# Perceiver block on one core: expert rows held as weights, their result turned through HBM, and the first batch of keys started behind that

## Chip, cores and metric

The kernel runs on one core of a Trainium2 chip. The metric is device time in microseconds (us) of one execution; lower is better. Before the change the median of three runs is 1183.1 us (1182.77 to 1184.92).

## What is computed

The input `x` (8 batches of 64 rows of 512) goes through six residual stages; `ctx_1024` (8 x 1601 rows of 512) is attended to in the first and the fourth. The change lies in the third (experts) and in the beginning of the fourth (cross attention), and in the normalisation between them.

```python
def _L0_ffn_ref(x, controller, f1, f2, bias):          # third stage, NE, ES, ESZ = 16, 4, 64
    grouped = x.reshape(x.shape[:-2] + (-1, ne, d))    # 32 groups of 16 rows
    logits = jnp.einsum('...btd,des->...btes', grouped, controller) + tie
    perm = (logits == jnp.max(logits, axis=-3, keepdims=True)).astype(x.dtype)
    sel = jnp.einsum('...btd,...btes->...besd', grouped, perm)
    inner = jax.nn.relu(jnp.einsum('...besd,desf->...besf', sel, f1) + bias)
    inter = jnp.einsum('...besf,esfd->...besd', inner, f2)
    out = jnp.einsum('...besd,...btes->...btd', inter, perm)

def _L1_xattn_ref(x, y, Wq, Wk, Wv, Wp, bp):           # fourth stage
    q, k, v = x @ Wq.T, y @ Wk.T, y @ Wv.T             # 16 heads of 32, y: 1601 rows a batch
    attn = softmax(SCALE * q k^T); out = attn v
    return out @ Wp.T + bp
```

For each of 64 experts (16 x 4) every group of 16 rows sends its row with the highest logit (`sel`, 32 rows an expert) through a 512-64-512 network, and the result goes back to that row.

## The kernel before

All engines run hand-written instruction lists that meet by semaphores. Up to the fourth stage, PSUM work goes through a ring of four banks (`SB`, called `BK`): `mid_jobs` lists every job that fills a bank and which engine (`d` VectorE, `a` ScalarE) reads it out; `open_bank` makes TensorE wait until the bank's previous job is read, `filled` and `readout` name the semaphores. Below, the mid part in the order of TensorE.

1. **Choices** (L1050 to L1062). `logit`, `permt` and `permn` are made; VectorE builds four tiles of choices `permb` (128 x 512, L1445, one for each 128 rows), copies `permx`, and only then begins `sel_out` (L913), which reads out half of the banks of `sel`; ScalarE reads out the others. GpSimd makes `rows_low` (L720), the remainder of the rows after rounding: wherever a product needs full precision its operands are split in a rounded high part and a low part, and three products are added.
2. **inner** (L1075). 256 products with a block of `f1` as the weights (128 x 64) and chosen rows moving (64 columns: 32 rows for each of two experts, of which half of the output is wanted). VectorE adds the bias and clips (L1462, L1467) into a zeroed tile that has zeros where the other expert's rows stand.
3. **inter** (L1088). 256 products, a block of `f2` as the weights (128 x 64), 64 columns moving. Result: features in the partitions; `intert` collects it.
4. **intert** (L415). 64 transposes of 128x128 bring the rows into the partitions (`intern`).
5. **y3, ln3** (L1104, L415). For each of four row tiles: `combination` (four products with `permx`, 32-column weights and 512 moving), add to `X`, layer normalisation on VectorE and ScalarE, transposes, split into `norm_high` and `norm3_low` (L837, L845).
6. **q4** (L431). The queries: `three_passes`, 12 products a bank, 48 in all. Then TensorE waits for their readout.
7. **FIRST4** (L431). Keys and values of the first context batch, in four pieces of its rows (512, 512, 256, 321 rows): per job 12 products of 128x512 and a readout by ScalarE (keys) or VectorE (values). A piece needs its chunk loaded, split by ScalarE and VectorE (L1704, L1499), and the weights `Wk4`, `Wv4` split (ScalarE L1691, GpSimd L725). After it come seven `BATCH4` lists, written by `attention`, in which scores of one batch (`s`, L1202) and the outputs (`o`, L1231) alternate with the projections of the next, and `LAST4`.

`running` issues products of no use to keep TensorE occupied while it would wait. SyncE issues all loads from one queue in program order: `f2` after `y2`, `Wk4` and `Wv4` after the last `inner`, `Wq4` after the last `inter`, the chunks of the first batch after the last `intert`.

Of the kernel before, what the change touches and what calls it, by code (L numbers as in the profile page):

```python
# [12 lines left out]
P = 128  # L13
B, T, D = 8, 64, 512
NC = D // P
# [10 lines left out]
EP = E // 2  # L26
G = B * T // NE
# [138 lines left out]
FIRST4 = [("h", 0), ("q", 0)] + EARLY4 + [("g", 0)]  # L166
BATCH4 = [attention(LATE4 + EARLY4, begins=b == 0, ahead=b < B - 2) for b in range(B - 1)]
CONTROL4 = "sohgq-mbpzelRNrEUA0C"
# [79 lines left out]

def mid_jobs():
# [30 lines left out]
    add("inner", 4, "d")  # L280
    add("inter", 16, "da")
    add("intert", 16, "da")
# [11 lines left out]
def build(nc, x, ctx_, ctx_end, W0, vecs, Wk, Wv, Wr, Wo, ctrl, f1, f2, Wq4, Wk4, Wv4,  # L294
# [7 lines left out]
    with ExitStack() as es:  # L302
# [40 lines left out]
        tiecol = sb("tiecol", [E, 1])  # L343
# [5 lines left out]
        minus_round = sb("minus_round", [P, 1])  # L349

        SC = psum("SC", [P, 2048])
        SB = psum("SB", [P, 2048])
        BK = [SB[:, k * 512:(k + 1) * 512] for k in range(4)]

# [110 lines left out]
        def by_batch(v):  # L465
# [15 lines left out]
        inner = Z[:, 1, :].rearrange("p (a k) -> p a k", k=2 * G)  # L481
        sel = R3.rearrange("p a c n -> p (a c n)").rearrange("p (c e g) -> p c e g", c=NC, g=G)
        intert = view(24576, 8192, NC, G, E)
        intern = view(16384, 8192, G // 2, D)

# [5 lines left out]
        batch4 = KW + VALS  # L491
        keys = [view(u * batch4, KW, HP, HK) for u in range(2)]
        vals = [view(u * batch4 + KW, VALS, KT_N, D) for u in range(2)]
        free4 = 2 * batch4

        low = [R[:, free4 + k * 2048:free4 + (k + 1) * 2048] for k in range(2)]
        wraw = R3[:, 0], R3[:, 2]

        low_r = [float32r(f"low{k}", free4 + k * 2048) for k in range(2)]
        high_r = [float32r("high0", free4 + 4096), float32r("high1", LT_AT)]  # L500
        wlow = [float32r(f"wlow{w}", R3_AT + 2 * w * 2048).rearrange("p (c n) -> p c n", n=D) for w in range(2)]
        whigh = [float32r(f"whigh{w}", R3_AT + (2 * w + 1) * 2048).rearrange("p (c n) -> p c n", n=D) for w in range(2)]
        wq4 = view(14336, 2048, NC, D)
        wp4 = view(0, 2048, NC, D)

        wq4_low, wq4_high, norm3_low = (cols(float32r(*a)) for a in (("wq4_low", 14336), ("wq4_high", 0),
                                                                    ("norm3_low", 2048)))
        norm_high = cols(high_r[1])
# [21 lines left out]
        short_keys = view(free4 + 6144, HP * MR, HP, MR)  # L530

        short_words = view(free4 + 6144, HP * MR + T)
        sums_inv = view(free4 + 6144 + HP * MR + T, NC * T)
# [13 lines left out]
        dt = [view(a, 2048, NC, D) for a in (2048, 4096, 6144, 8192)]  # L547
        normed4 = view(10752, 3 * D, 3, D)
        on5 = view(12288, 512, 2, 256)
        v5 = R[:, free4:free4 + 4096].rearrange("p (b j n) -> p b j n", j=HP // 2, n=P)  # L550
        k5 = view(free4 + 4096, 2048, NC, B * T)
# [10 lines left out]
        wq8 = view(10240, 512).bitcast(mybir.dt.int8).rearrange("p (c n) -> p c n", n=D)  # L562
        wq32 = view(10240, 512).bitcast(mybir.dt.int32).rearrange("p (c n) -> p c n", n=D // 4)
        wqt = view(12800, 1024).bitcast(BF16).rearrange("p (c n) -> p c n", n=D)
        xqt = view(13824, 1024).bitcast(BF16).rearrange("p (c n) -> p c n", n=D)
        xq = view(14848, 2048, NT, D)
        y6 = view(16896, 2048, NT, D)
        wsrow = view(18944, 512)
        bqrow = view(19456, 512)
# [10 lines left out]
        def _(sp):  # L580
# [41 lines left out]
            inc(sp.dma_start(CW[:, :, :], natural(ctrl.rearrange("d e s -> d (e s)"))), "cw_in", 16)  # L622
            inc(sp.dma_start(tiecol[:, :], tie), "cw_in", 16)
# [1200 lines left out]
```

## Time and profile before

| what | value |
|---|---|
| median of 3 runs | 1183.1 us (1182.77 to 1184.92) |
| the profiled execution, its own time | 1185.86 us |
| its span | 1183.4 us |
| mean granted TensorE clock, of full speed | 0.987 |
| TensorE busy | 96% |
| VectorE / ScalarE / GpSimd busy | 53% / 37% / 28% |
| DMA moved | 115.73 MB, mean 98 GB/s |

The page says how long each engine was occupied and gives the chain of work that ended last, followed back from the last instruction. TensorE is occupied nearly all the time, so a stage is worth what TensorE spends in it, and any work that can be put under another wait of TensorE is free. A matmul's mean duration is longer than the distance between two of them, since they are pipelined; distances are read from the chain (us of a piece over the number of instructions in it). A plain 32-bit product is two matmul records; one of a split operand is one.

### The profile page before, as it was taken

What the parts mean: (1) busy time and instruction counts of PE and PEld (TensorE: products, weight loads), DVE (VectorE), ACT (ScalarE), POOL (GpSimd) and SP (SyncE); (2) the same over time, 40 slices, a digit from 0 to 9 for tenths busy, and PEclk for the clock granted to TensorE, in tenths of its full rate; (3) what the DMA queues carried; (4) which work ended last, traced back from release to release, by engine and by line L of the source; (5) the groups of instructions that cost most, each with busy time, mean ns of one, the idle gap of its engine ahead of it and who ended that gap; (6) DMA issues with size and microseconds to landing.
All of it is one profiled execution on the core that took longest, in us unless ns stands there. A gap on an engine that the chain in (4) does not pass through costs nothing.

```text
span 1183.4 us, 35099 instructions
## 1 busy us (share of the span) xinstructions
PE 1139.0 (96%) x16121; PEld 857.7 (72%) x16122; DVE 621.7 (53%) x979; ACT 433.0 (37%) x824; POOL 331.6 (28%) x362
## 2 busy tenths in 40 slices
PE   8988999989899999999999999999999999999896
PEld 5533454579689789788788888888888888856573
DVE  2011259554512655655655655555664565486667
ACT  1010153214233434543533533443443534435342
POOL 0000000014000243434344333424424343355412
PEclk9899999999999999999999999999999999999898
DMA  9999981243101101101100200200200111320000
GB/s 364 375 415 406 393 319 44 106 181 132 58 18 59 38 20 60 38 20 58 40 20 25 73 20 25 73 20 25 71 22 25 38 38 40 117 76 2 20 2 36
DMA packets 27619, 115.73 MB, mean 98 GB/s; under 512 B 2504, under 2 KB 3016, under 8 KB 22352
## 3 DMA queue, kind: packets, MB, share of 16 engines
q1 hardware_dynamic: 27472, 113.50, 25.9%
q8 instruction: 126, 2.06, 0.7%
q14 instruction: 21, 0.17, 0.0%
HBM read 112.44 MB, written 1.05 MB: 96 GB/s over the span
## 4 chain that ended last, share of the span: by engine, by line
PE 89%; DVE 5%; DMA 4%; issue 2%; ACT 1%; SPq 0%; DVEq 0%; ACTq 0%
PE SB L431 50%; PE SB L422 7%; PE SC L1202 6%; PE SB L1231 4%; DMA R<-in_ctx_t 3%; PE SB L1267 2%; PE SC L1011 2%; PE SC L987 1%; PE SB L987 1%; PE SB L1088 1%; PE SB L1075 1%; PE SC L1194 1%; PE SB L1250 1%; PE SB L1275 1%; PE SB L415 1%
## 5 line engine op out<-in xcount | busy, mean ns | idle before, releaser
L1715 ACT COPY R<-SB 64x512 f32<-64x512 f32 (+1 forms) x224 | 116.3, 519 | 190.9 <-PE SB L431 189.0
L431 PE MATMUL SB<-high,whigh 128*128 128x512 f32 (+2 forms) x512 | 180.4, 352 | 1.1 <-ACT Z L444 1.1
L1518 DVE TENSOR_REDUCE LN<-SC 128x64 f32<-128x768 f32 x128 | 116.6, 953 | 121.7 <-PE SC L1202 121.6
L431 PE MATMUL SB<-high,wlow 128*128 128x512 f32 (+2 forms) x512 | 178.5, 349 | 0.0
L431 PE MATMUL SB<-low,whigh 128*128 128x512 f32 (+2 forms) x512 | 177.0, 346 | 0.0
L431 PE MATMUL SB<-wlow,high 128*128 128x512 f32 (+1 forms) x416 | 165.5, 398 | 0.0
L431 PE MATMUL SB<-whigh,high 128*128 128x512 f32 (+1 forms) x416 | 164.3, 395 | 0.0
L431 PE MATMUL SB<-whigh,low 128*128 128x512 f32 (+1 forms) x416 | 164.0, 394 | 0.0
L736 POOL TENSOR_TENSOR added<-LN 128x768 f32<-128x768 f32 x32 | 58.7, 1834 | 251.1 <-ACT LN L1747 251.1
L736 POOL TENSOR_TENSOR added<-Z 128x768 f32<-128x768 f32 x32 | 58.6, 1833 | 243.8 <-ACT Z L1747 243.8
L431 PEld LDWEIGHTS SB<-high,whigh 128*128 128x128 f32 x512 | 97.0, 189 | 13.5 <-issue 1.4
L431 PEld LDWEIGHTS SB<-high,wlow 128*128 128x128 f32 x512 | 97.1, 190 | 10.9
L431 PEld LDWEIGHTS SB<-low,whigh 128*128 128x128 f32 x512 | 96.8, 189 | 10.1
L1742 ACT COPY LN<-SC 128x128 f32<-128x128 f32 x64 | 17.0, 265 | 218.7 <-PE SC L1211 218.3
L1493 DVE COPY R<-SB 128x512 f32<-128x512 f32 (+1 forms) x104 | 71.1, 685 | 47.5 <-PE SB L431 46.5
L431 PEld LDWEIGHTS SB<-wlow,high 128*128 128x128 f32 (+1 forms) x416 | 76.8, 185 | 18.0
L431 PEld LDWEIGHTS SB<-whigh,low 128*128 128x128 f32 (+1 forms) x416 | 76.5, 184 | 18.0
L431 PEld LDWEIGHTS SB<-whigh,high 128*128 128x128 f32 (+1 forms) x416 | 76.8, 185 | 16.7
L1202 PE MATMUL SC<-qb,R 32*64 32x64 f32 x6144 | 87.3, 232 | 1.4 <-issue 1.4
L1533 DVE TENSOR_TENSOR LN<-SC,LN 128x768 f32<-128x768 f32 x64 | 58.3, 953 | 49.8 <-ACT LN L1742 49.8
L1533 DVE TENSOR_TENSOR Z<-SC,LN 128x768 f32<-128x768 f32 x64 | 58.2, 951 | 42.8 <-ACT LN L1742 42.8
L1202 PEld LDWEIGHTS SC<-qb,R 32*64 32x64 f32 x6144 | 78.3, 130 | 1.6 <-issue 1.6
(234 smaller groups left out, 1852.1 us busy)
## 6 DMA issues: line engine op xcount, KB each, us to landing
R<-in_ctx_t SPq DMA_DIRECT2D x32, 1024.0 KB, 6.5
R<-in_ctx SPq DMA_DIRECT2D x8, 3072.0 KB
R<-in_ctx_t SPq DMA_DIRECT2D x16, 644.0 KB, 7.0
R<-in_f SPq DMA_DIRECT2D x4, 2048.0 KB, 15.3
R<-in_f SPq DMA_DIRECT2D x1, 8192.0 KB, 24.9
R<-in_ctx_t SPq DMA_DIRECT2D x12, 512.0 KB, 3.6
R<-in_Wk SPq DMA_DIRECT2D x3, 1024.0 KB, 9.8
R<-in_Wv SPq DMA_DIRECT2D x3, 1024.0 KB, 8.1
```

The lines of the kernel that those rows point to most:

```text
L422: last = pe.matmul(bk[:, :], lhs(k), rhs(k), start=k == 0, stop=k == NC - 1)
L431: last = pe.matmul(out_, lhs[a][:, k, :], rhs[b][:, k, :], start=n == 0, stop=n == 3 * NC - 1)
L736: inc(pool.tensor_tensor(added[:, :], p4_flat[w][0], p4_flat[w][1], ALU.add), "added4")
L987: last = pe.matmul(banks[w * T:(w + 1) * T, at + a:at + e], gt[:, k, p * P + w * T:p * P + (w + 1) * T], piece(slots[c][w], c)[:, k, a:e], ...
L1011: last = pe.matmul(banks[w * T:(w + 1) * T, out1_at], pt1[0:n, t, w * T:(w + 1) * T], cn[u][w][0:n, t, :], start=t == 0, stop=t == KT_N - 1)
L1202: last = pe.matmul(sc_half[g][64 * j:64 * j + 64, r, a * T:(a + 1) * T], keys[u][rows, x, a * P + 64 * j:a * P + 64 * j + 64], qb[rows, x, ...
L1231: last = pe.matmul(BK[3][j * HD:(j + 1) * HD, pairs * T:(pairs + 1) * T], vals[side][0:m, t, h * HD:(h + 1) * HD], probabilities, start=t ...
L1267: last = pe.matmul(bk[:, 0:at_.stop - at_.start], weight[:, k, ec * P:(ec + 1) * P], LT[:, k, at_], start=k == 0, stop=k == NC - 1)
L1493: inc(dve.tensor_copy(dst, src(BK[n])), f"read4_{n}")
L1518: inc(dve.tensor_reduce(tops[:, r * T:(r + 1) * T], sc_head[:, :, r, 0:6 * T].rearrange("p g (a q) -> p q g a", q=T), AX.XY, ALU.max), "ha ...
L1533: inc(dve.tensor_tensor(p4_half[x % 2][g], sc_half[g][:, :, 0:6 * T].rearrange("p r (a q) -> p r a q", q=T), top.unsqueeze(2).to_broadcast ...
L1715: last = act.copy(keys[nu][64 * half:64 * half + 64, pairs, first * P:first * P + full], src[:, :, 0:full])
```

## The change

- **inner** is turned round: the chosen rows (32 rows of one expert, 128 x 32) are the weights and 64 columns of `f1` move; four experts go to four column groups of the array. Still 256 products. The controller's columns are laid out in another order for it (`slot_at`), and the tie is added as a row. Two banks hold all of `inner`; 8 transposes in two banks (`innert`) bring its features into the partitions, where bias and clipping are applied.
- **inter**: 64 products, 32 rows of an expert as the weights (64 x 32), 512 columns of `f2` moving; two row groups and four column groups, two banks for each of eight steps `m`.
- **The turn through HBM**: instead of 64 transposes, each step's two banks go by one DMA (128 x 1024, 512 KB) to a scratch tensor in HBM; when all eight have landed, 32 DMAs of 16 partitions x 4 x 512 (128 KB) bring them back as `intern`, eight for each row tile. `Wq4` is loaded after the second tile.
- **First batch behind it**: the first chunk and `Wk4` are loaded after the first bank of `inner`, and the first piece's four key jobs and four value jobs stand among `c` (combination) and `t` (transposes of ln3) in FIRST4; `q` comes after them. FIRST4 takes its banks from `SC` instead of `SB`. The splits of the first chunk and of `Wv4` go to GpSimd, in pieces of 128x512.
- **Choices**: tiles 0 and 1 of `permb` on VectorE, 2 and 3 on GpSimd; `permx` after `sel_out`.
- `three_passes` goes over the four row blocks for one pair of parts before the next pair; this holds for all its products, in the batches too. The buffers' addresses change; adding `bprow` moves into FIRST4.

```diff
+    def spread_choice(eng, tt, name):
+        inc(eng.tensor_tensor(permb[:, tt, :, :], permn[:, tt, :].unsqueeze(2).to_broadcast([P, E, 8]),
+                              gmask[:, :].unsqueeze(1).to_broadcast([P, E, 8]), ALU.mult), name)
...
-                k, (a, b) = n // 3, ((0, 0), (0, 1), (1, 0))[n % 3]
+                k, (a, b) = n % NC, ((0, 0), (1, 0), (0, 1))[n // NC]
...
-FIRST4 = [("h", 0), ("q", 0)] + EARLY4 + [("g", 0)]
+FIRST4 = [K0[0], K0[1], ("c", 0), K0[2], ("c", 1), ("t", 0), K0[3], ("c", 2), ("t", 1), ("v", 0), ("c", 3), ("t", 2),
+          ("v", 1), ("t", 3), ("v", 2), ("v", 3), ("h", 1), ("q", 0)] + REST4 + [("g", 0)]
```

SyncE:

```diff
-            sp.wait_ge(*filled("inner", 3))
-            inc(sp.dma_start(wraw[0], natural(Wk4)), "wk4_in", 16)
-            inc(sp.dma_start(wraw[1], natural(Wv4)), "wv4_in", 16)
-            sp.wait_ge(*filled("inter", 15))
-            inc(sp.dma_start(wq4, natural(Wq4)), "wq4_in", 16)
...
+            sp.wait_ge(*filled("inner", 0))
+            inc(sp.dma_start(wraw[0], natural(Wk4)), "wk4_in", 16)
+            load_chunk(0, 0)
+            sp.wait_ge(*filled("inner", 1))
+            inc(sp.dma_start(wraw[1], natural(Wv4)), "wv4_in", 16)
+            for m in range(EM):
+                for r in range(2):
+                    sp.wait_ge(*readout("inter", 2 * m + r))
+                inc(sp.dma_start(scratch[:, m], inter[:, m]), "scratch_out", 16)
+            sp.wait_ge(sem("scratch_out"), 16 * EM)
+            rows = scratch.rearrange("(j a r) m s d -> r j (m s) a d", j=4, r=2)
+            for tt in range(NT):
+                for r in range(2):
+                    for j in range(4):
+                        at = r * E + j * 2 * EM
+                        inc(sp.dma_start(intern[at:at + 2 * EM, 4 * tt:4 * tt + 4, :],
+                                         rows[r, j, :, 4 * tt:4 * tt + 4]), f"intern_in{tt}", 16)
+                if tt == 1:
+                    inc(sp.dma_start(wq4, natural(Wq4)), "wq4_in", 16)
```

TensorE:

```diff
+            for i in range(2):
+                bk = open_bank(pe, "inner", i)
+                for m in range(4 * i, 4 * i + 4):
+                    if m % 2 == 0:
+                        pe.wait_ge(sem(f"f1_in{m // 2}"), 16)
+                    for r in range(2):
+                        at = (m % 4 * 2 + r) * ESZ
+                        for k in range(NC):
+                            for j in range(4):
+                                column = slot(m % 2, j, r) * ESZ
+                                last = pe.matmul(bk[32 * j:32 * j + 32, at:at + ESZ], sel[:, k, slot_at(m, j, r), :],
+                                                 f1s[m // 2][:, k, column:column + ESZ],
+                                                 start=k == 0, stop=k == NC - 1)
+                last.then_inc(filled("inner", i)[0], 1)
+            for i in range(2):
+                pe.wait_ge(*readout("inner", i))
+                transposes(pe, "innert", i, [(inner[:, m * P:(m + 1) * P], P, P) for m in range(4 * i, 4 * i + 4)])
+            running(pe, 0.6)
             pe.wait_ge(sem("f2_in"), 16)
+            for m in range(EM):
+                if m % 4 == 0:
+                    pe.wait_ge(*readout("innert", m // 4))
+                    pe.wait_ge(sem("inner_t"), m // 4 + 1)
+                bks = [open_bank(pe, "inter", 2 * m + r) for r in range(2)]
+                for j in range(4):
+                    for r in range(2):
+                        last = pe.matmul(bks[r][32 * j:32 * j + 32, :], innert[64 * r:64 * r + 64, m, j, :],
+                                         f2s[64 * r:64 * r + 64, 4 * m + j, :], start=True, stop=True)
...
             def combination(tt):
-                for i in range(4):
-                    pe.wait_ge(*readout("intert", 4 * tt + i))
+                pe.wait_ge(sem(f"intern_in{tt}"), 16 * 8)
...
+                        if steps is FIRST4 and c == 0 and (ecs[0] == 0 or kind == "v"):
+                            pe.wait_ge(sem("wlow"), 1 if kind == "k" else 2)
+                            pe.wait_ge(sem("split_first"), 1)
```

ScalarE (the readouts of `inter`) and GpSimd:

```diff
-            for w, name in enumerate(("wk4_in", "wv4_in")):
-                evacuate(act, "a", "inter", inter_dst, range(8 * w, 8 + 4 * w))
-                act.wait_ge(sem(name), 16)
-                inc(act.copy(whigh[w], wraw[w]), "whigh")
...
+            evacuate(act, "a", "inner", lambda i: (inner[:, i * 512:(i + 1) * 512], bank("inner", i)[:, :]))
+            act.wait_ge(*filled("inner", 1))
+            act.wait_ge(sem("wk4_in"), 16)
+            inc(act.copy(whigh[0], wraw[0]), "whigh")
+            evacuate(act, "a", "inter", inter_dst, range(0, 8))
+            act.wait_ge(sem("chunk_in0"), 16)
+            inc(act.copy(high_r[0], low[0]), "high")
+            evacuate(act, "a", "inter", inter_dst, range(8, 16))
...
+            pool.wait_ge(*readout("permt", 0))
+            for tt in (2, 3):
+                spread_choice(pool, tt, "permb_p")
+            pool.wait_ge(sem("whigh"), 1)
+            low_part(pool, wlow[0], wraw[0], whigh[0], "wlow")
+            pool.wait_ge(sem("high"), 1)
+            low_part(pool, cols(low_r[0]), cols(low[0]), cols(high_r[0]), "split_first")
```

TensorE after the first `inner` product, before the change (`ident,R` are the transposes of `intert`, `R,Z` a combination, `ident,LN` those of ln3):

```order
L1075 MATMUL SB<-R 64x64 x256
L864 MATMUL SC<-ident 128x128 x7
L1088 MATMUL SB<-Z,R 64x64 x256
L864 MATMUL SC<-ident 128x128 x2
L415 MATMUL SB<-ident,R 128x128 x64
L1104 MATMUL SB<-R,Z 32x512 x8
L864 MATMUL SC<-ident 128x128 x8
L415 MATMUL SB<-ident,LN 128x128 x4
```

and in the changed kernel (L450 is `three_passes`; `high_54` and `low_52` are parts of the first chunk, `whigh_58` and `wlow_56` of `Wk4`):

```order
L1141 MATMUL SB<-R 32x64 x256
L434 MATMUL SB<-ident,Z 128x128 x8
L927 MATMUL SC<-ident 128x128 x2
L1158 MATMUL SB<-R,Z 32x512 x64
L450 MATMUL SC<-high_54,whigh_58 128x512 x4
L450 MATMUL SC<-high_54,wlow_56 128x512 x4
L450 MATMUL SC<-low_52,whigh_58 128x512 x4
...
L1168 MATMUL SB<-R,Z 32x512 x4
```

Two key jobs (24 products, the second left out above since it reads like the first) now stand between the last `inter` product and the first combination, and the 64 transposes are gone.

SyncE's queue in the changed kernel, from the load of `f2` on:

```order
L656 DMA R<-in_f 128x32x512
L664 DMA R<-in_Wk 128x4x512
L661 DMA R<-in_ctx_t 128x2048
L667 DMA R<-in_Wv 128x4x512
L672 DMA inter_rows<-R 128x1024 x8
L679 DMA R<-inter_rows 16x4x512 x16
L682 DMA R<-in_Wq 128x4x512
L679 DMA R<-inter_rows 16x4x512 x16
L683 DMA Z<-in_bp 128x512
L661 DMA R<-in_ctx_t 128x2048
```

Eight writes and 32 reads are put into the one queue, between the load of `Wv4` and that of the second chunk; the load of `Wq4` stands in their middle.

GpSimd in the changed kernel, from `rows_low` on:

```order
L766 TENSOR_TENSOR rows_low<-LN,rows_high 128x512 x4
L473 TENSOR_TENSOR permb<-Z,gmask 128x512 x2
L776 TENSOR_TENSOR wlow_56<-R,whigh_58 128x512 x4
L776 TENSOR_TENSOR low_52<-R,high_54 128x512 x4
L785 CAST whigh_59<-R 128x512 x4
L776 TENSOR_TENSOR wlow_57<-R,whigh_59 128x512 x4
L748 CAST wq_high<-R 128x512 x4
L752 TENSOR_TENSOR wq_low<-R,wq_high 128x512 x4
```

The choices (`permb`), the low part of the first chunk (`low_52`) and the rounding of `Wv4` (`whigh_59`) are new on this engine; the others were there in pieces four times as large.

## Rows read from the trace of the kernel before

**Rows 1.** The page: busy time, share of the span and instructions of each engine.

```profile
PE 1139.0 (96%) x16121; PEld 857.7 (72%) x16122; DVE 621.7 (53%) x979; ACT 433.0 (37%) x824; POOL 331.6 (28%) x362
```

**Rows 2.** The chain that ended last, 238 to 386 us: start, us, what.

```profile
238.17 0.04 DVE permb L1445
238.82 4.07 DVE permb L1445 x3
...
244.28 7.33 PE SB L1062 x24
...
252.59 15.15 PE SB L1075 x512
267.74 1.76 PE SC L864 x14
269.50 7.73 PE SB L1088 x260
...
286.03 7.18 PE SB L415 x64
293.21 1.04 PE SB L1104 x8
...
294.27 0.70 DVE X L1384
...
296.56 0.66 DVE LN L804
...
309.08 11.16 PE SB L431 x48
...
321.28 63.73 PE SB L431 x319
385.01 0.21 PE SC L1194 x4
```

**Rows 3.** Windows of PE: its busy time, granted clock, DMA share, GB/s.

```profile
241.30:244.28 2.98, 0.04 (x2) 1.00 1.05 386
...
245.50:248.90 3.40, 3.40 (x9) 0.51 1.05 387
```

**Rows 4.** Groups by shape, 225 to 325 us: busy us, mean ns; then idle.

```profile
L725 POOL TENSOR_TENSOR wlow<-R,whigh 128x2048 fp32r<-128x2048 f32 x2 | 9.1, 4555 | 37.9 <-ACT whigh L1691 37.9
...
L705 POOL CAST wq_high<-R 128x2048 fp32r<-128x2048 f32 x1 | 1.9, 1894 | 1.7 <-DMA R<-in_Wq 1.7
...
L444 ACT COPY R<-SB 128x512 f32<-128x512 f32 x16 | 9.4, 586 | 28.7 <-PE SB L1088 25.3 <-PE SB L415 3.4
...
L1691 ACT CAST whigh<-R 128x2048 fp32r<-128x2048 f32 x2 | 3.8, 1902 | 0.0
...
L444 DVE COPY R<-SB 128x512 f32<-128x512 f32 x16 | 11.1, 692 | 13.3 <-PE SB L1088 10.3 <-PE SB L415 3.0
...
L1467 DVE TENSOR_SCALAR Z<-Z 128x512 f32<-128x512 f32 x4 | 1.7, 428 | 0.1
```

**Rows 5.** DMA issues: tile, operation, count, KB each, us to landing (median).

```profile
R<-in_Wk SPq DMA_DIRECT2D x1, 1024.0 KB, 5.9
...
CW<-in_controller SPq DMA_DIRECT2D x1, 128.0 KB, 2.1
```

**Rows 6.** SyncE's timeline, first and last of four issues: start, us of the issue.

```profile
87.44 0.33 SPq L590 DMA_DIRECT2D R<-in_ctx  x1
...
88.65 0.40 SPq L591 DMA_DIRECT2D R<-in_ctx_end  x1
```

**Rows 7.** PE's timeline: two neighbours with different weights in the choices' products.

```profile
239.57 0.39 PE L1062 MATMUL SB<-permb,rows_low 128*128 128x512 f32 x1
...
239.80 0.40 PE L1062 MATMUL SB<-permb,rows_high 128*128 128x512 f32 x1
```

**Rows 8.** GpSimd's timeline, around the choices: start, us, instruction.

```profile
235.39 6.34 POOL L720 TENSOR_TENSOR rows_low<-LN,rows_high 128x512 fp32r<-128x512 f32 x4 [75.69 <-ACT rows_high L1684]
```

**Rows 9.** The chain again: outputs of a head pair, with four column groups.

```profile
410.77 1.59 PE SB L1231 x104
```

More of the change, by code:

```diff
@@ L353, in build, with ring4 @@
         BK = [SB[:, k * 512:(k + 1) * 512] for k in range(4)]
+        def ring4(steps, n):
+            return SC[:, n * 512:(n + 1) * 512] if steps is FIRST4 else BK[n]
         def view(a, n, *dims):
@@ L653, in load_batch @@
             def load_batch(b):
-                for c in range(KC):
+                for c in range(b == 0, KC):
                     if c >= 2:
@@ L703, in split_weight @@
             def split_weight(pool, w, high, low, name):
-                inc(pool.tensor_copy(high, w), name)
+                for c in range(NC):
+                    last = pool.tensor_copy(high[:, c, :], w[:, c, :])
+                inc(last, name)
                 pool.wait_ge(sem(name), 1)
-                inc(pool.tensor_tensor(low, w, high.bitcast(F32), ALU.subtract), name)
+                for c in range(NC):
+                    last = pool.tensor_tensor(low[:, c, :], w[:, c, :], high[:, c, :].bitcast(F32), ALU.subtract)
+                inc(last, name)
             inc(pool.memset(causal[:, :], 0.0), "causal")
@@ L1080, in _ @@
-            running(pe, 1.6)
-            pe.wait_ge(sem("f2_in"), 16)
-            for q in range(4):
-                pe.wait_ge(*readout("inner", q))
-                for c in range(NC):
-                    bk = open_bank(pe, "inter", 4 * q + c)
-                    for j in range(8):
-                        for r in range(2):
-                            last = pe.matmul(bk[64 * r:64 * r + 64, j * 64:(j + 1) * 64],
-                                             f2s[:, 8 * q + j, c * P + 64 * r:c * P + 64 * r + 64],
-                                             inner[:, 8 * q + j, :], start=True, stop=True)
-                    last.then_inc(filled("inter", 4 * q + c)[0], 1)
@@ L1092, in _ @@
-            running(pe, 0.6)
-            all_read(pe, "inter", 16)
-            for gp in range(G // 2):
-                transposes(pe, "intert", gp, [(intert[:, c, 2 * gp:2 * gp + 2, :].rearrange("p g e -> p (g e)"), P, P)
-                                              for c in range(NC)])
+            for i in range(2):
[12 more added lines that the diff above has]
+                last.then_inc(filled("inner", i)[0], 1)
@@ L1469, in _ @@
-            evacuate(dve, "d", "inter", inter_dst)
-            evacuate(dve, "d", "intert", lambda gp: (intern[:, gp, :], bank("intert", gp)[:, :]))
-            for tt in range(NT + 1):
-                if tt < NT:
-                    norm(dve, 3, add_row("y3"), tiles=range(tt, tt + 1))
-                if tt:
-                    norm_low(dve, 3, tt - 1, norm3_low)
-            dve.wait_ge(sem("bp_in"), 16)
-            for tt in range(NT):
-                inc(dve.tensor_tensor(X[:, tt, :], X[:, tt, :], bprow, ALU.add), "xbp")
+            evacuate(dve, "d", "inner", lambda i: (inner[:, i * 512:(i + 1) * 512], bank("inner", i)[:, :]))
@@ new lines, in _ @@
+            for i in range(2):
+                dst = innert[:, 4 * i:4 * i + 4].rearrange("p m j g -> p (m j) g")
+                dve.wait_ge(*filled("innert", i))
+                dve.tensor_tensor(dst, bank("innert", i)[:, :].rearrange("p (a g) -> p a g", g=G),
+                                  fbias[:, 16 * i:16 * i + 16].unsqueeze(2).to_broadcast([P, 16, G]),
+                                  ALU.add).then_inc(readout("innert", i)[0], 1)
+                dve.wait_ge(*readout("innert", i))
+                inc(dve.tensor_scalar(dst, dst, 0.0, None, ALU.max), "inner_t")
@@ L1502, in run4 @@
                 for kind, x in steps:
-                    if kind == "v":
+                    if kind == "c":
+                        norm(dve, 3, add_row("y3"), tiles=range(x, x + 1))
+                    elif kind == "t":
+                        norm_low(dve, 3, x, norm3_low)
+                    elif kind == "v":
                         n = tile_keys(x)
@@ L1510, in run4 @@
                         split_low(x)
+                        if steps is FIRST4 and x == KC - 1:
+                            dve.wait_ge(sem("bp_in"), 16)
+                            for tt in range(NT):
+                                inc(dve.tensor_tensor(X[:, tt, :], X[:, tt, :], bprow, ALU.add), "xbp")
                     elif kind == "l":
```

211 lines of the change are left out of this document (105 added, 106 removed).

## The prediction

> **What bounds the kernel now.** The page comes first: TensorE is occupied 96% of the span [rows 1], so the question is which of its stages shrink. The chain that ended last gives the stages on the trace's clock [rows 2]: choices from 238.17, `inner` from 252.59, useless products 267.74, `inter` from 269.50, transposes from 286.03, combinations and normalisation from 293.21, queries from 309.08, FIRST4 from 321.28, first scores at 385.01. The change touches all of this and, apart from the order inside `three_passes`, nothing after it. So the sum is: when does the changed kernel reach its first scores? Next come the windows around the choices: TensorE stood idle for 3.0 us while VectorE built choices, and behind that its granted clock was 0.51, the lower of its two levels, for 3.4 us [rows 3]. Last come durations of the other engines [rows 4] and the DMA queue [rows 5, 6], which becomes part of the path.
>
> **Choices: 4.5 us less.** Four tiles take VectorE from 238.17 to 242.89, 1.18 each [rows 2], and only then does it read banks. With two tiles it begins at 240.6; eight readouts of 0.69 [rows 4] keep up with products 0.23 apart [rows 7]. GpSimd is through with `rows_low` (four in 6.34 from 235.39 [rows 8]) at 241.7. One tile there costs between a quarter of `wlow` (1.14 [rows 4]) and a `rows_low` (1.6); I take 1.3, since most of VectorE's work beside it then reads PSUM as it does beside `wlow`. The last tile is ready at 244.3, the second half of the products runs from 243.3 to 247.0 without the idle stretch and its low clock, the last readout (0.59) and the start of the next stage bring `inner` to 248.1. If VectorE blocked GpSimd and a tile took 2.6, it would be 2.6 later.
>
> **inner: 7.0 less.** Now 16.9 from its start to that of `inter`. The new products (128 rows, 32 columns, 64 moving, four column groups) have an exact likeness in the outputs of a head pair: 104 records, 52 products, in 1.59 us, 30.6 ns each [rows 9]. So 256 take 7.8. Eight transposes cost 0.11 each (7.18 for 64 [rows 2]); readout 0.69, bias about 0.69 and clipping 0.43 [rows 4] of the first bank lie on the path, the second bank's lie partly under it: 2.1. `inter` begins at 258.0.
>
> **inter: 6.4 less.** Now 16.5. A combination has the nearest form, four products of 512 in four column groups: 1.04 [rows 2]. A step `m` has eight in four column and two row groups. If the row groups run side by side, eight steps take 8.3, else 16.6; I take 8.3, as each row group has its own bank. ScalarE's queue adds stalls of the ring of banks: behind its wait for `Wk4` (issued 252.1, 5.9 to landing [rows 5]) and the 1.9 of `whigh` stand its readouts, which are there at 260.0 only, and in the middle another 1.9 for the chunk's `high` [rows 4]. That costs TensorE 0.5 and 1.3. `inter` ends at 268.1.
>
> **The turn, and the first batch in front of it: 10.6 less.** Now 99.0 from 286.03 to 385.01. Two chains compete for TensorE's next step.
> - GpSimd: `wlow` from 260.0, four pieces of 1.3, then the chunk's low part from 265.3, until 270.4. TensorE waits 2.3 us for that; two key jobs, 24 products of 0.2325 (11.16 for 48 [rows 2]), last until 276.0.
> - DMA: 3 MB of loads from 252.1 and 4 MB of writes from 260 on share a path that moved 386 GB/s when full [rows 3]: 2.7 us a MB. With 3 us until the first bytes flow, the loads end at 263 and the writes at 274. The last write alone would be through at about 272. SyncE waits for all eight, and behind that wait stand the reads, `Wq4` and the second chunk.
>
> The reads are what the trace of before does not show: no transfer there fills 16 partitions. The fast end is the issue, 0.4 us each (three steps in 1.21 [rows 6]), plus 2.1 to the landing of a 128 KB load [rows 5]. The slow end is an eighth of the full rate for an eighth of the partitions: 48 GB/s, 2.7 us each, 87 us for 32. I take the fast end, because 32 of them are in flight one behind another, their pieces (2 KB) are those of a weight load, and the 128 KB load took no longer than this start-up time. Then the row tiles are there at 279.5, 283, 289 (behind 2.7 for `Wq4`) and 292.5.
>
> TensorE waits 3.5 for the first; after that I charge the low clock of rows 3, 3.4 x 0.49 = 1.7. Combination 1.0, key job 2.8 and the 1.7: 285.0. Combination, transposes (0.45), key job: 289.3. Again with a value job: 293.6. The last combination ends at 294.6; its normalisation takes 2.95 (294.27 to 297.22 [rows 2]), which transposes and a value job cover; the last two value jobs end at 303.9, the queries (11.2) at 315.1. Of FIRST4's 63.7 eight jobs (22.3) are done, 41.4 are left: first scores at 356.5. The sum, 4.5 + 7.0 + 6.4 + 10.6, is 28.5.
>
> **Costed at nothing.** The rounding and splitting of `Wv4` on GpSimd (about 7 from 270.4) is done at 278, its user comes at 290. `Wq4` lands at about 287 and is split by 294, its user comes at 304. The second chunk is asked for at 294.6, needs 5.9 and two splits, and is wanted at 315. Without that cover each would show in full. Adding `bprow` lies under FIRST4's products. The order in `three_passes` changes no count, and neighbours with different weights already start 0.23 apart [rows 7].
>
> The span would be 1154.9; against the median of 1183.1 (the profiled execution's own time, 1185.86, lies 2.5 above its span, which is near the median) I predict **1155**.
>
> **Rivals.**
> 1. *Row groups of `inter` do not run side by side*: +8.3 on TensorE, and the last write 8 later, so the reads start 6 later: **1161**. For it: no row has this form. Chance 0.10.
> 2. *The reads come slower.* TensorE keeps its order, so a late tile holds up the key and value jobs behind it. With d us a read, the last tile is there at 274 + 2.1 + 2.7 + 32 d and 64.6 follow it (combination, two sets of transposes, three value jobs, queries, rest, low clock). First scores come at 343.4 + 32 d, the gain is 41.6 - 32 d. In the middle of the two ends, d = 1.1, it is 6.4: **1176**. For it: sixteen engines meet in few partitions, and neither end is near a row with few partitions. Chance 0.22 for d from 0.75 to 1.22.
> 3. *The reads eat all of it*, d from 1.22 to 1.38, the gain within 0.2%: **1183**. Chance 0.12.
> 4. *The reads decide against it*: the same mechanism above d = 1.30 turns the sign; at d = 1.5 the kernel takes **1190**, at the slow end 1228. Chance 0.08.
> 5. *The new order of `three_passes` slows its products.* Neighbours with the same weights are no longer neighbours. Some 2,700 products lie behind FIRST4's first piece, so 28.5 us are gone at 10.5 ns each; at 15 ns the time is **1195**. Against it: rows 7 and the equal distances in the queries. Chance 0.03.
>
> The Trainium skill speaks for the second to fourth: "SBUF — State Buffer", section "Door 1: The DMA port swizzle", says that a DMA into 16 neighbouring partitions reaches four of sixteen ports, measured at 104 GB/s for 1 MiB, and its section on two DMAs that several in flight hardly help. By that page, as an estimate, a read takes 1.26 us and the time is 1182. No run here shows it; the trace of before neither agrees nor disagrees.
>
> **How the numbers follow.** The forecast has 0.45, the rivals 0.10, 0.22, 0.12, 0.08 and 0.03. About 0.2% (2.4 us) is what a measurement of this kernel can tell from no change. Faster are the forecast and the first two rivals, 0.77; same the third, 0.12; slower the last two, 0.11. The range reaches down to 1148 (no wait for the first tile and no low clock, 5.2, and 2 from smaller pieces) and up to 1183, into the third rival; its upper half, the last two and the edges are left out. The forecast's own range is 1148 to 1163.
>
> **What would show it.** In the changed profile: `inner` some 8 us long and beginning near 248; GpSimd's two tiles done before 245; eight steps of `inter` about 1.04 apart; the last write landed near 274; reads 0.4 apart, four tiles within 19 us of it; TensorE idle twice, 2 to 4 us, before the first key job and the first combination; product distances of 0.23 in the batches. The prediction is wrong if tiles arrive 9 us or more apart, if a step of `inter` takes 2 us, or if the distance of the products moves.

## The result, and the profile after

| what | before | changed |
|---|---|---|
| median | 1182.53 us (1180.43 to 1184.92, 10 runs) | 1178.78 us (1173.97 to 1180.97, 10 runs) |
| ratio, 95% interval | | 0.9962 (0.9951 to 0.9973) |
| span of the profiled execution | 1183.4 us | 1177.1 us |

The kernel became 3.7 us faster where 28.5 were forecast. The chain that ended last shows where the rest stayed (start, us, what; changed kernel; compare [rows 2]; L1141 is `inner`, L434 transposes, L1158 `inter`, L1168 a combination, L1263 the first scores):

```profile
247.70 2.32 PE SB L1141 x149
250.01 2.38 issue
252.39 2.68 PE SB L1141 x127
255.07 1.22 issue
256.29 3.64 PE SB L1141 x128
259.93 2.83 issue
262.76 2.35 PE SB L1141 x108
265.11 1.90 PE SB L434 x8
...
267.58 4.08 PE SB L1158 x64
...
274.69 2.00 PE SB L1158 x31
...
277.44 5.54 DMA inter_rows<-R
...
298.88 20.99 DMA R<-inter_rows
...
382.81 0.22 PE SC L1263 x4
```

Read it against the forecast. `inner` begins at 247.70 (forecast 248.1), but takes 17.4 us to 265.11 instead of 7.8. `inter` runs from 267.58 to 276.7, about as long as forecast. The last write has landed at 282.98 (forecast 274). The last read is issued at 298.88 and lands 21 us later, at 319.87 (forecast 292.5). First scores stand at 382.81 instead of 356.5; in the kernel before they stood at 385.01.

What TensorE waited for between 240 and 400 us (us in total, times, longest):

```profile
PE SB L1168 <- DMA R<-inter_rows: 17.1, 4, 8.3
PE SB L1141 <- issue: 6.4, 3, 2.8
PE SC L450 <- POOL low L776: 2.5, 1, 2.5
```

The third line is the wait for GpSimd that was forecast as 2.3. The first two are what has to be explained: 17.1 us of waiting for the reads, and 6.4 us in three pauses of `inner` in which TensorE waited for nothing that the profile shows.

The gain at the first scores is 2.2 us, that of the two profiled spans 6.3. The rest is not put down to the change: 31 other executions of the kernel before, timed beside the experiments, have spans from 1178.7 to 1183.9 us, 28 of them shorter than the profiled 1183.4, so the profiled one was a long one.

### The profile page after: what moved, and what is told of

Read it like the earlier page. It is cut to its first block, busy times and chain, and to the rows that moved or that the text cites. A ratio compares the mean times of both kernels' runs of the same rounds, so it can differ in the third digit from the quotient of the medians.

```text
span 1177.1 us, 34125 instructions
## 1 busy us (share of the span) xinstructions
PE 1112.1 (94%) x15614; PEld 825.1 (70%) x15614; DVE 607.9 (52%) x960; ACT 427.2 (36%) x816; POOL 342.6 (29%) x384
## 4 chain that ended last, share of the span: by engine, by line
PE 85%; DMA 6%; DVE 4%; issue 2%; SPq 1%; ACT 1%; POOL 0%; DVEq 0%; POOLq 0%; ACTq 0%
PE SB L450 45%; PE SB L441 7%; PE SC L1271 6%; PE SC L450 4%; PE SB L1300 4%; DMA R<-in_ctx_t 3%; PE SB L1336 2%; PE SC L1050 2%; PE SC L1074 2%; DMA R<-inter_rows 2%; PE SC L927 1%; PE SC L1263 1%; PE SB L1319 1%; SPq L679 1%; PE SB L1074 1%
## 5 line engine op out<-in xcount | busy, mean ns | idle before, releaser
L1779 ACT COPY R<-SB 64x512 f32<-64x512 f32 (+1 forms) x196 | 101.8, 519 | 149.3 <-PE SB L450 147.6
L450 PE MATMUL SB<-whigh,low 128*128 128x512 f32 (+1 forms) x376 | 106.1, 397 | 0.0
L450 PE MATMUL SB<-high,whigh 128*128 128x512 f32 (+2 forms) x448 | 105.9, 352 | 0.0
L450 PE MATMUL SB<-whigh,high 128*128 128x512 f32 (+1 forms) x376 | 105.6, 396 | 0.0
L450 PE MATMUL SB<-wlow,high 128*128 128x512 f32 (+1 forms) x376 | 105.6, 396 | 0.0
L450 PE MATMUL SB<-high,wlow 128*128 128x512 f32 (+2 forms) x448 | 104.5, 349 | 0.0
L450 PE MATMUL SB<-low,whigh 128*128 128x512 f32 (+2 forms) x448 | 103.8, 348 | 0.0
L450 PEld LDWEIGHTS SB<-high,whigh 128*128 128x128 f32 x448 | 75.7, 189 | 11.6
L450 PEld LDWEIGHTS SB<-high,wlow 128*128 128x128 f32 x448 | 75.7, 191 | 8.2
L450 PEld LDWEIGHTS SB<-whigh,low 128*128 128x128 f32 (+1 forms) x376 | 68.4, 183 | 17.9
L450 PEld LDWEIGHTS SB<-low,whigh 128*128 128x128 f32 x448 | 74.3, 189 | 9.5 <-issue 0.2
L450 PEld LDWEIGHTS SB<-wlow,high 128*128 128x128 f32 (+1 forms) x376 | 68.1, 184 | 16.2
L450 PEld LDWEIGHTS SB<-whigh,high 128*128 128x128 f32 (+1 forms) x376 | 67.4, 184 | 14.1
```

Source lines behind the costliest of these rows:

```text
L1779: last = act.copy(keys[nu][64 * half:64 * half + 64, pairs, first * P:first * P + full], src[:, :, 0:full])
```

## The experiments

**E1: the turn at full width.** The experts get another order, so that a write's 64 rows lie at one distance in HBM and a row tile can be read in one piece. `turned_rows` is a view of the scratch tensor for that order; the scratch's shape, the counts that are waited for and the order of the controller's columns change with it and are left out here.

```diff
 def slot_at(m, j, r):
-    return j * 2 * EM + 2 * m + r
+    return 8 * m + 4 * r + j
...
-                inc(sp.dma_start(scratch[:, m], inter[:, m]), "scratch_out", 16)
+                for r in range(2):
+                    inc(sp.dma_start(turned_rows[r, m], inter[r:P:2, m]), "scratch_out", 16)
...
-                        inc(sp.dma_start(intern[at:at + 2 * EM, 4 * tt:4 * tt + 4, :],
-                                         rows[r, j, :, 4 * tt:4 * tt + 4]), f"intern_in{tt}", 16)
+                inc(sp.dma_start(intern[:, 4 * tt:4 * tt + 4, :], scratch[:, 4 * tt:4 * tt + 4, :]), f"intern_in{tt}", 16)
```

Expected:

> Edit: the experts are laid out in the order (m, r, j), so that the turn needs 16 writes of 64 partitions x 2 x 512 (256 KB) and only four reads, each of 128 partitions x 8 KB in one piece. Same bytes, same computation. Theory A (a read into 16 neighbouring partitions is slow, about 1.0 us per 128 KB, and this set the end of the changed kernel): the last write lands near 283 as in the changed kernel, the tiles then land about 2.7 us apart (2.7 more behind Wq4), the first at 288, the last at 299; TensorE waits about 3 us instead of 17.1 for them; first scores near 365 instead of 382.8, so about 1161 us. Rival B (a transfer that reads back what was just written to HBM is slow, whatever its shape): tiles still 8 to 10 us apart, time within 3 us of 1178.8.

Measured: 1165.79 us, ratio to the kernel before 0.9844 (0.9828 to 0.9859); first scores at 365.87. The waits of TensorE (`inner` is L1138 here, a combination L1165):

```profile
PE SB L1138 <- issue: 8.2, 3, 4.2
PE SB L1165 <- DMA R<-inter_rows: 3.1, 1, 3.1
```

and from the chain:

```profile
280.64 3.23 DMA inter_rows<-R
283.89 4.75 DMA R<-inter_rows
```

The last write lands at 283.9, 0.9 later than in the changed kernel; the first tile is there 4.75 us later, and there is no second wait. The four tiles land at 288.6, 291.1, 296.8 and 299.3, as theory A had them. Theory A holds, rival B falls: what was just written to HBM comes back at full width as fast as any load (422 GB/s in a window shown under E2). The first scores came 0.9 us later than expected, the median 4.8 later; the profiled execution, 1163.03 us, was the shortest of the four.

**E2: the same 32 reads, spread over more partitions.** The order of the experts is that of E1, the reads stay 16 partitions and 128 KB in pieces of 2 KB.

```diff
-                        inc(sp.dma_start(intern[at:at + 2 * EM, 4 * tt:4 * tt + 4, :],
+                        inc(sp.dma_start(intern[r * E + j:(r + 1) * E:4, 4 * tt:4 * tt + 4, :],
                                          rows[r, j, :, 4 * tt:4 * tt + 4]), f"intern_in{tt}", 16)
```

Expected:

> Edit: still 32 reads of 16 partitions x 4 x 512 (128 KB) in pieces of the same size, but each goes to every fourth partition of 64 instead of to 16 neighbours (experts in another order; same computation). Theory A1 (neighbouring partitions share the way in; the Trainium skill, SBUF - State Buffer, Door 1, has four ports for 16 neighbours and eight for 16 partitions spread over 64): a read takes 0.5 to 0.6 us instead of 1.0, the last tile lands near 305 instead of 320, the time is about 1165. Rival A2 (128 KB and a start of its own for each read set the rate, wherever it lands): a read still takes 0.9 to 1.1 us, the time is 1176 to 1181.

Measured: 1169.9 us, ratio 0.9879 (0.9864 to 0.9894); first scores at 373.06. Two-microsecond windows in which only reads ran (us, busy time of PE, PEld, DVE, ACT, POOL, granted clock, share of the DMA engines, GB/s). The changed kernel:

```profile
289.00:291.00 2.00, 0.00 (x0) 0.00 (x0) 0.00 (x0) 0.00 (x0) 0.00 (x0) 0.50 1.09 128
```

E2, early and late among its reads:

```profile
289.00:291.00 2.00, 0.24 (x4) 0.20 (x8) 0.00 (x0) 0.00 (x0) 0.00 (x0) 0.50 0.63 203
301.00:303.00 2.00, 0.17 (x1) 0.00 (x0) 0.64 (x2) 1.16 (x2) 1.92 (x3) 1.00 1.10 229
```

E1:

```profile
287.00:289.00 2.00, 0.32 (x4) 0.16 (x8) 0.00 (x0) 0.00 (x0) 0.06 (x1) 0.96 1.00 422
```

With the DMA engines fully occupied (share 1.0 and above), 16 neighbouring partitions take 128 GB/s, 16 partitions spread over 64 take 229, 128 partitions 422. So A1 holds: between the first two the size and the number of the transfers are the same, and the place of the partitions alone makes the difference. The step from 229 to 422 is not separated in this way: E1's reads are larger as well. By the prediction's formula a read of E2 costs 0.65 us, above A1's 0.5 to 0.6, the last tile lands at 308.8 instead of 305, and the time came out 5 us above A1's. Another bound appeared: early on the DMA engines are only 0.63 occupied, since SyncE needs longer to issue such a read, 0.59 us and 0.04 until the next (chain of E2):

```profile
283.40 0.59 SPq L678
```

against 0.43 and 0.04 in the changed kernel. 32 reads and `Wq4` at 0.63 are 20.8 us, so the last one leaves at about 304 and not earlier. The first tile's wait is 5.2 us here (8.3 in the changed kernel), the second tile has none, the third 3.0.

**E3: the loads after `inner`.** `Wk4` and the first chunk were loaded after the first bank of `inner`, in its middle.

```diff
-            sp.wait_ge(*filled("inner", 0))
+            sp.wait_ge(*filled("inner", 1))
             inc(sp.dma_start(wraw[0], natural(Wk4)), "wk4_in", 16)
             load_chunk(0, 0)
-            sp.wait_ge(*filled("inner", 1))
```

Expected:

> Edit: Wk4 and the first chunk are loaded after the second bank of inner instead of the first (ScalarE takes their rounding after its readouts of inter). Theory C (TensorE's own instructions come by DMA in blocks of 256, and the pause before a block grows when the DMA engines are full): the last pause of inner, 2.83 us in the changed kernel while both loads ran, falls to 1.2 as the pause without loads; inner takes about 15.8 us instead of 17.4; the pauses stand again at every 256 instructions. Rival D (the pause comes from TensorE, e.g. from its low clock or from waiting for PSUM): the last pause stays at 2.5 to 3.0 us. The total moves little either way (1175 to 1182), since the key jobs now wait for their weight.

Measured in one execution: 1181.3 us. The chain in `inner` (L1140):

```profile
252.30 1.99 PE SB L1140 x127
254.29 1.90 issue
256.19 1.99 PE SB L1140 x128
258.18 1.73 issue
259.92 1.77 PE SB L1140 x108
```

The last pause falls from 2.83 to 1.73 (not to 1.2), and `inner` takes 14.4 us (247.29 to 261.69) instead of 17.4. The better quantity is the distance from one burst to the next: 3.73 us for the last block here, 6.47 in the changed kernel, and 3.89 against 3.90 for the block before, during most of which no load ran in either. A pause is what is left of that distance when the products are done: where the clock was low (128 records in 3.64 us) the pause looked shorter. E1 makes the same comparison at the same clock: it has the loads where the changed kernel has them, its 128 records take 1.99 us as here, and the next burst begins 6.19 us after the last:

```profile
256.22 1.99 PE SB L1138 x128
258.21 4.20 issue
262.41 3.20 PE SB L1138 x108
```

C holds, D falls; the total did not move, since the key jobs then waited 7.6 us for their weight's and chunk's low parts.

**E4: the old order in `three_passes`.**

```diff
-                k, (a, b) = n % NC, ((0, 0), (1, 0), (0, 1))[n // NC]
+                k, (a, b) = n // 3, ((0, 0), (0, 1), (1, 0))[n % 3]
```

Expected:

> Edit: three_passes again takes the three pairs of parts of one row block before the next block, as before the change. Expected by the rows (distance of the products equal in both traces, 0.23 us): no difference, 1178.8 within 2 us. Rival 5 of the prediction (the new order costs 10 ns a product): about 28 us faster, 1150.

Measured: 1180.09 us, ratio 0.9961 (0.9947 to 0.9975), beside the changed kernel's 0.9962. The order costs nothing; rival 5 falls.

**E5: E1 and E3 together.** The diffs of E1 and E3; the part of E3 on ScalarE, which both have, is

```diff
-            act.wait_ge(*filled("inner", 1))
+            evacuate(act, "a", "inter", inter_dst, range(0, 8))
             act.wait_ge(sem("wk4_in"), 16)
             inc(act.copy(whigh[0], wraw[0]), "whigh")
-            evacuate(act, "a", "inter", inter_dst, range(0, 8))
+            evacuate(act, "a", "inter", inter_dst, range(8, 16))
             act.wait_ge(sem("chunk_in0"), 16)
             inc(act.copy(high_r[0], low[0]), "high")
-            evacuate(act, "a", "inter", inter_dst, range(8, 16))
```

Expected:

> Edit: the full-width turn of e1 and the late loads of e3 together. Theory: what e3 saved in inner (14.4 us instead of 17.4) was hidden there behind the slow reads; with wide reads it should show in part. inner ends near 262, the last write lands at 280 to 281 (3 MB of loads and 4 MB of writes from 262 on, 2.6 us a MB), the key jobs start at 281 (GpSimd's split of the first chunk is late now) and end at 287, the first tile is there at 285 to 286. So the bound changes from the tile (288.6 in e1) to the key jobs: first scores near 362.5 instead of 364.25, 1164 us. Rival: the later split costs more than inner gives, key jobs start at 284 or later, the time is 1167 or more.

(The 364.25 given there for E1 is where its last piece before the scores begins; the scores themselves begin at 365.87.) Measured: 1162.91 us, ratio 0.9835 (0.982 to 0.9851); first scores at 363.63, 2.2 earlier than in E1, the key jobs now waiting 7.6 us for GpSimd and the combinations 0.5 for their tiles. The last write landed at 282.8 (expected 280 to 281) and the first tile at 287.7 (285 to 286), both about 2 late; the key jobs began at 279.3, and the rival falls. By the intervals the times of E1 and E5 can't be told apart; the traces can. Both beat the changed kernel and the one before.

**E6: all choices on VectorE.**

```diff
-            for tt in (0, 1):
+            for tt in range(NT):
                 spread_choice(dve, tt, "permb_d")
```

with GpSimd's two left out. Expected:

> Edit: all four tiles of choices on VectorE again, the rest as changed. The step of the prediction: 4.5 us later, with it 1183.3. By the theory of the instruction blocks part of it may come back, since the load of f2 is then over before the first pause of inner: 3.8 to 4.9 us later, 1182.5 to 1183.7. Rival: the slow reads hide it (TensorE waits 17 us for them anyway): 1178.8 within 1. Against the rival: the reads start when the last write has landed, and that moves with inner.

Measured: 1181.26 us (1177.08 to 1185.9), ratio 0.9982 (0.9967 to 0.9997). `inner` begins 4.0 us later (251.74) and the last write lands 4.2 later (287.18), as the step says. But the first scores come only 1.3 later (384.13): the wait for the reads is 13.6 instead of 17.1. The medians differ by 2.5 us, and the intervals overlap a little. So the step is right at its place and between 1 and 4 us at the end; how much of it the reads give back is not settled, since their own pace changes by up to 4 us from run to run (the third tile came 29.2 us behind the last write in the changed kernel, 27.0 here, and from 26.2 to 30.2 in the traces of E3, E4, E7 and E8, which have the same reads).

**E7: nothing behind the turn.** The eight jobs of the first piece go back behind the queries.

```diff
-FIRST4 = [K0[0], K0[1], ("c", 0), K0[2], ("c", 1), ("t", 0), K0[3], ("c", 2), ("t", 1), ("v", 0), ("c", 3), ("t", 2),
-          ("v", 1), ("t", 3), ("v", 2), ("v", 3), ("h", 1), ("q", 0)] + REST4 + [("g", 0)]
+FIRST4 = [("c", 0), ("c", 1), ("t", 0), ("c", 2), ("t", 1), ("c", 3), ("t", 2), ("t", 3), ("h", 1), ("q", 0)] + K0 + [
+          ("v", t) for t in range(4)] + REST4 + [("g", 0)]
```

Expected:

> Edit: the eight key and value jobs of the first piece stand behind the queries, as before the change; loads, splits and turn as changed. The tiles land as in the changed kernel (293, 301, 312, 320), nothing is done while TensorE waits for them: last combination 320 to 321, normalisation and transposes until 325.5, queries 10.9, eight jobs 22.2, rest 41.7: first scores near 400 instead of 382.8, so 17 us slower, about 1196, which is slower than the kernel before. Rival: the waits shrink because the reads run faster when TensorE is quiet; less than 10 us slower.

Measured: 1199.45 us, ratio 1.0135 (1.0116 to 1.0154): 20.7 slower than the changed kernel, and slower than the kernel before. TensorE's wait for the reads is 32.8 us (four waits, the longest 15.4). The eight jobs are the cover without which the turn loses. The 3 us over the expectation lie behind the last tile: the queries take 12.77 instead of 10.88, behind a stretch in which TensorE was mostly idle, and the normalisation ends 1 us later than worked out.

**E8: `inner` with twice the columns.**

```diff
-                        at = (m % 4 * 2 + r) * ESZ
+                        at = min((m % 4 * 2 + r) * ESZ, 384)
...
-                                column = slot(m % 2, j, r) * ESZ
+                                column = min(slot(m % 2, j, r) * ESZ, 896)
-                                last = pe.matmul(bk[32 * j:32 * j + 32, at:at + ESZ], sel[:, k, slot_at(m, j, r), :],
-                                                 f1s[m // 2][:, k, column:column + ESZ],
+                                last = pe.matmul(bk[32 * j:32 * j + 32, at:at + P], sel[:, k, slot_at(m, j, r), :],
+                                                 f1s[m // 2][:, k, column:column + P],
```

Expected:

> Edit: each product of inner moves 128 columns of f1 instead of 64 (clipped at the edge), same 256 products and the same count of instructions; its result is no longer that of the experts, everything after it works on other numbers. Theory C (inner is paced by the arrival of its instructions, one block of 256 in 3.7 to 3.9 us, 6.2 to 6.5 while loads fill the DMA engines): the added columns fill the pauses, inner takes 17 to 19.5 us as with 64 columns (17.4), and the pauses shrink from 6.4 us to under 2.5. Rival D (each product pays for its columns and the pauses are something else): 7.8 us more for the same pauses, 25 us.

Measured in one execution: 1177.51 us. The chain in `inner`:

```profile
248.46 4.34 PE SB L1141 x149
...
253.28 3.70 PE SB L1141 x127
257.00 3.70 PE SB L1141 x128
260.70 2.77 issue
263.47 4.65 PE SB L1141 x108
```

A burst of 127 records takes 3.70 us at full clock instead of 1.99 (E3), and yet the bursts begin 4.82, 3.72 and 6.47 us apart, against 4.69, 3.90 and 6.47 in the changed kernel. `inner` takes 19.7 us, 0.2 over C's range and far from D's 25, and the whole difference to 17.4 lies in the last burst, behind which there is no block to wait for. The pauses fall from 6.4 to 3.2, not below 2.5: the one that is left is where the loads run. So the first and the third distance are set by the blocks and not by the work in them. The second is now no longer than its burst (3.72 and 3.70), and the last burst, which nothing follows, pays for its columns in full.

**E9: E1 with half of `inner`.**

```diff
-                        for k in range(NC):
+                        for k in range(2):
...
-                                                 start=k == 0, stop=k == NC - 1)
+                                                 start=k == 0, stop=k == 1)
```

Expected:

> Edit: e1 with half of inner left out: its products run over two of the four blocks of the 512 inputs (128 products, 512 instructions of TensorE instead of 1024), so what follows works on other numbers. Theory C: two blocks of instructions instead of four, inner takes 8 to 10 us (half of the 17.7 of e1, with one or two pauses left), though at 30.6 ns a product half of it would be 3.9. With that length, which is about what the prediction gave the whole of inner (7.8), and wide reads, the rest of the prediction's sum should come out: last write landed 274 to 277, key jobs from 270 to 272 on, first tile at 279 to 282, first scores 356 to 359 (forecast 356.5), 1154 to 1158 us. Rival: something else than inner and the reads was priced wrong (loads and writes share the DMA engines for longer, GpSimd's split comes later); first scores at 361 or later.

Measured: 1154.95 us, ratio 0.9746 (0.9722 to 0.977). From the chain (`inner` is L1138):

```profile
248.46 2.32 PE SB L1138 x148
250.78 2.83 issue
253.61 3.09 PE SB L1138 x108
...
272.43 4.48 DMA inter_rows<-R
...
276.93 4.94 DMA R<-inter_rows
```

With an `inner` of 8.2 us and wide reads the sum of the prediction comes out within 3.4 us: last write 276.9, first tile 281.9, first scores 359.86, which is 0.9 above the expected range and below the rival's 361. That the time is the 1155 forecast for the changed kernel is in part luck: from the first scores to the end of the span the profile of E9 has 794.4 us, where the forecast took over 798.4 from the profile of the kernel before. Half of the products are missing in E9, so it is no version to use; it shows that these two terms were the ones mis-sized, and that no third of more than some 3 us is left.

## Why the prediction was wrong, step by step

**The choices: right.** `inner` begins at 247.70 instead of 252.59, 4.9 earlier, 4.5 forecast; E6 gives 4.0 of it back when undone.

**inner: the step that failed first.** It said: products like the outputs of a head pair [rows 9], 30.6 ns each, so 256 take 7.8 us. They took 17.4. The price of a product was right: 149 records in 2.32 us are 31 ns for two. What it left out is the number of instructions. Rows 9 show 104 records, with a weight load for each 208 instructions; `inner` has 1024 in a row, and TensorE stops after every 256. The windows of the changed kernel show one such block (busy time and count of PE, then of PEld, and so on):

```profile
252.40:255.10 2.70, 2.67 (x127) 2.43 (x128) 0.00 (x0) 0.45 (x1) 0.00 (x0) 0.70 0.03 6
255.10:256.30 1.20, 0.01 (x2) 0.01 (x2) 0.00 (x0) 0.14 (x1) 0.00 (x0) 0.50 0.43 61
256.30:259.95 3.65, 3.63 (x128) 3.43 (x128) 0.00 (x0) 0.00 (x0) 0.00 (x0) 0.50 0.99 375
259.95:262.75 2.80, 0.00 (x0) 0.00 (x0) 0.00 (x0) 0.00 (x0) 0.00 (x0) 0.93 0.60 240
```

127 records and 128 weight loads, then nothing; 128 and 128, then nothing. Behind the first burst the blocks follow each other at 3.3 to 3.9 us over all the runs, at 6.2 to 7.0 where loads occupy the DMA engines (0.99 in the third line). From its start to that of `inter` the stage went from 16.9 to 19.9 us where 9.9 was forecast. The waits for the four loads of `f1` are not the reason: they stand before records 1, 129, 257 and 385, the pauses behind 149, 276 and 404.

That the blocks come by DMA is shown by their number and their times. The page of the changed kernel has 15,614 matmuls and as many weight loads, and a DMA queue for instructions with 122 packets; the kernel before has 32,243 and 126. That is 256 instructions a packet in both (packets, MB, share; changed, then before):

```profile
q8 instruction: 122, 2.00, 0.7%
...
q8 instruction: 126, 2.06, 0.7%
```

In the trace of the changed kernel one packet of this queue, 16,384 bytes, lands before the end of each pause, at 250.99, 254.99 and 261.18 us, and TensorE goes on 1.40, 1.30 and 1.58 us later. The second packet left 1.15 us after the burst in front of it had begun, the third, with the loads in the DMA engines, 3.97 us after. What passes in the last 1.3 to 1.6 us is not shown.

The kernel before took the same 1024 instructions of its `inner` in 15.15 us [rows 2], 3.79 a block, but without a pause, so there it is not shown whether its products or the blocks set the pace. A pause could be seen in its trace, though, and in the very outputs of a head pair from which the price was taken, at a later place:

```profile
1029.78 1.11 PE SB L1231 x79
1030.89 1.56 issue
```

Before it, from 1028.14 on, 256 instructions had passed in 1.64 us. But 512 in a row took nowhere in that trace less than 7.46 us, and 1024 nowhere less than 15.08, twice the 7.8 of the forecast.

The Trainium skill, "Runtime: NRT & Kernel Launch", section "Instruction fetch mechanics", has the same blocks of 256 instructions, and calls their cost mostly hidden; in this stage it was not, with 6.4 us of pauses.

**inter: right.** Four steps in 4.08 us are 1.02 each (1.04 forecast), so the row groups run side by side; 9.1 us in all against 10.1. Rival 1 falls.

**The turn: the step that failed second.** It said: the fast end, 0.4 us a read, because many are in flight, their pieces are 2 KB, and a 128 KB load takes no longer than its start-up. The runs put the price at (319.87 - 282.98 - 2.1 - 2.7) / 32 = 1.0 us a read (d in the rivals). None of the three reasons touched what decided it, which 16 partitions are written; E2 changed that alone. Many in flight did not help either: eight reads in a row go to all 128 partitions between them, and together they moved 128 GB/s. The second rival was the case that came (its 1176 is 1177 by its own sum, 1183.4 - 6.4): by its own formula d = 1.0 leaves 9.6 us, and the 9 us by which the last write came late through `inner` take nearly all of that; 2.2 were measured. The Trainium skill's four ports for 16 neighbouring partitions ("SBUF — State Buffer", "Door 1: The DMA port swizzle") gave 1182, nearer to the result than the forecast, in part by luck: a read cost 1.0 and not its 1.26, and the long `inner` made up for that. Its 104 GB/s for four ports is 128 to 132 here; from four ports to eight it measured 104 and 189 GB/s, 1.8 times, and the trace agrees with the step (229 / 128 = 1.8).

Between them the two steps carry the miss. First scores were forecast at 356.5 and came at 382.8, 26.3 later. E1 takes 16.9 of it away by the reads, though its last write lands 0.9 later, E9 another 6.0 by the length of `inner`; 3.4 are left, in which is a start of `inner` that was 0.8 later in E9's profile.

**The cover: right, and worth more than the text made of it.** E7 puts the eight jobs in front at 20.7 us; without them the change would have been on the other side, as in rival 4, at a d of only 1.0.

**Costed at nothing: right.** No wait of TensorE for `Wv4`, `Wq4` or the second chunk appears in its list of waits; the order in `three_passes` makes no difference (E4).

What was to show it wrong did: tiles 9 us or more apart were named, and they landed at 293.1, 301.0, 312.1 and 319.9, once 11.1 us apart (with `Wq4` between) and twice just under 8; all four within 19 us of the last write were forecast, and it was 36.9.

## What to carry to other kernels

A rate taken from a short burst holds for a burst: before multiplying it by a large count, count the instructions, weight loads included, and see how fast any stage of the trace took that many in a row (here 256 once in 1.64 us, but 1024 never in less than 15.08). Price a transfer by the partitions that it touches, and not by its bytes alone: shape the layout in HBM, and the order of whatever is free to be ordered (here the experts), so that every transfer spans all of them. A new wait is affordable where work of the next stage can be put under it, and the size of that cover is to be worked out as carefully as the wait.

## What was not expected of the hardware

- Behind the first burst of this stage a block of 256 instructions of TensorE followed the last in no less than 3.34 us (E2 and E5; 3.89 and 3.90 in E1 and the changed kernel), in 6.2 to 7.0 while loads occupied the DMA engines (6.19 in E1, 6.47 in the changed kernel, 7.02 in E4, E6 and E7). Doubling the columns of each product left the distances as they were (4.82, 3.72, 6.47 against 4.69, 3.90, 6.47).
- 32 reads queued one behind another into 16 neighbouring partitions each move 128 to 132 GB/s with the DMA engines shown as fully occupied; at full width, in larger reads, they moved 422 (E1).
- Issuing a DMA whose destination steps over four partitions took SyncE 0.59 us, one with neighbouring partitions 0.43.
